# A decoder kernel on 8 NeuronCores: latent scores of the first pair set between the last key products, one GpSimd add for two, and copies that are waited for one by one

## The chip, the cores and the metric

The kernel runs on the eight cores of one Trainium2 chip. Every core holds 4 of the 32 sequences (64 tokens of 256 features each, so 256 tokens) and does all the work for them alone; nothing is exchanged between cores. The metric is the device time of one launch in microseconds (us) as the slowest core has it.

## What is computed

Two decoder layers follow each other, each with self attention, cross attention over a context of 64 tokens with 64 features, and a feed-forward part, with a layer norm after every one of the six. The change lies in the fifth part, the latent cross attention of the second layer:

```python
q_hk = (hidden_q @ Wq.T).reshape(Bv, Sv, H, K)
q_big = jnp.einsum('bshk,hkq->bshq', q_hk, w_kc_q)            # 16 heads, 192 wide
q_big = _apply_rope(q_big, sin_q[None, :, None, :], cos_q[None, :, None, :])
kv_r = _apply_rope(kv_c, sin_k[None], cos_k[None])
q_r = jnp.einsum('bshq,hqr->bhsr', q_big, W_qr)
k_r = jnp.einsum('bld,hdr->bhlr', kv_r, W_kr)
scores = jnp.einsum('bhsr,bhlr->bhsl', q_r, k_r)
attn = jax.nn.softmax(scores, axis=-1)
ctx_c = jnp.einsum('bhsl,bld->bhsd', attn, kv_r)
```

The rotation is `x * cos + _rotate_half(x) * sin`, where `_rotate_half` gives the two halves as `[-x2, x1]`.

## The kernel before

Tokens come in two tiles of 128, each a pair of sequences; `p` counts these pairs. Nothing is scheduled by a planner: every engine has its program written out in the order in which it runs, and engines wait for each other by semaphores. `wait_done(eng, sem, n)` waits until step n is done, `wait_freed(eng, sem, n, back)` until step n - back is done, so that a buffer is free.

Weights are folded beforehand, so that only two products are left for the queries of the latent attention. Both are made three times (high by high, high by low, low by high part), since each operand is held as a high part in a short format and its remainder. The work is cut into 4 units `u` of 4 heads. What follows is called the query stage (`query_pe`, `query_dve`, `query_pool`, `query_act`), and for unit `u` it is:

- **make** (TensorE, L1673): three tiles `t`, each of two halves of the 192 rotated features, 12 matmuls of 128x256 for a tile, so 36 for a unit, into PSUM banks 0 to 5, two for a tile.
- **multiply** (VectorE, L1720): a tile's two banks times (cos, sin) and then times (sin, cos), two instructions of 128x512, into four quarters of `turned`.
- **combine** (GpSimd, L1736 and L1737): quarter 0 minus quarter 1, quarter 2 plus quarter 3, two instructions of 128x256.
- **high** (ScalarE, L1752): the sum is written as the high part into `rotated`.
- **low** (VectorE, L1708): the sum minus its high part. In VectorE's order `low` of tile j stands behind `multiply` of tile j + 2.
- **key products** (TensorE, `to_keys`, L1688): two pairs of heads, 12 matmuls of 128x256 each, into banks 6 and 7. They give the "key queries", which meet the bare context and need no keys of their own. The first pair of a unit needs tiles 0 and 1, the second tiles 1 and 2.
- **copy** (ScalarE, L1759): each bank is copied into `qts`, entry `2u + pair` of 8. Semaphore `qry.out` counts these copies.

On TensorE the key products of unit `u` stand behind make of unit `u + 1`. The last ones, of unit 3, stand behind those of unit 2 with nothing between. On ScalarE the three `high` of unit `u + 1` stand ahead of the two copies of unit `u`. The key products of a unit wait at their start for both copies of the unit before.

Then comes the softmax stage (`soft_pe(latent)` and its fellows). For each pair `p` there are 32 matmuls of 64x64 (L804) for the scores: two sequences `b`, two halves `c` of the partitions, 8 entries of `qts`. In the trace such a matmul leaves two records, so a pair has 64. They wait for all 8 copies and stand behind a small matmul (L791) whose two columns the scores overwrite. The scores of pair 0 lie in banks 0 and 1. VectorE then takes the row maximum (L1052), subtracts it (L1059), ScalarE exponentiates (L982), VectorE sums (L1066) and scales (L1073). TensorE turns the result (L826), and so on to the output.

Of the kernel before, what the change touches and what calls it, by code (L numbers as in the profile page):

```python
# [11 lines left out]
ALU = mybir.AluOpType  # L12
ACT = mybir.ActivationFunctionType
# [9 lines left out]
P = 128  # L23
PAIRS = B // 2
TOK = B * S
KC = D // P
E, I = 8, 512
GT = min(512, TOK)
H1, QC, KV = 16, 192, 64
QH = QC // 2  # L30
# [40 lines left out]
def shape_tables():  # L71

    out = {}
    r = np.arange(P)
    out["ident"] = np.eye(P)
    col = np.arange(P)
    out["kvz_mask"] = np.concatenate([r[:, None] // 16 == col[None, :] // 16, r[:, None] // 16 == np.arange(8)[None, :]], 1)
    sin, cos = rope_tables(S, 16, False)
    sign = np.where(np.arange(16) < 8, -1.0, 1.0)
    out["cos16"], out["sin16"] = np.tile(cos, (2, 1)), np.tile(sin * sign, (2, 1))  # L80
    out["mask_g4"] = (r[:, None] % 64) // 16 == np.arange(4)
    out["mask_g8"] = (r[:, None] % 64) // 8 == np.arange(8)
    sin, cos = rope_tables(S, QC, True)
    rows = (np.arange(3)[None, :] * P + r[:, None]) % QH
    kinds = [cos[:, :QH], sin[:, :QH], sin[:, QH:], cos[:, QH:]]
    out["rope_q"] = np.stack([k.T[rows] for k in kinds], 1).reshape(P, -1)
    sin, cos = rope_tables(S, KV, True)
    sign = np.where(np.arange(KV) < KV // 2, -1.0, 1.0)
    out["cos64"], out["sin64"] = np.tile(cos, (2, 1)), np.tile(sin * sign, (2, 1))
    fold = [(0, 0), (1, 0), (1, 1), (2, 1)]  # L90
    out["mask_fold"] = np.stack([(t * P + r) // QH == 2 * p + h for t, p in fold for h in range(2)], 1)
    out["iota8"] = np.tile(np.arange(8), (P, 1))
    out["own_half"] = r[:, None] // 64 == np.arange(2)[None, :]
    out["negsq"] = np.full((P, 1), -0.5)
    return np.concatenate([np.asarray(out[n], np.float32).reshape(P, w) for n, w in TABLES], 1)
# [23 lines left out]
def wait_done(eng, sem, unit, times=1):  # L119

    eng.wait_ge(sem.sem, sem.base + (unit + 1) * times)


def wait_freed(eng, sem, unit, back, times=1):

    if isinstance(unit, int) and unit < back:
        return
    eng.wait_ge(sem.sem, sem.base + (unit + 1 - back) * times)
# [6 lines left out]
def decoder(nc, dram, out):  # L135

    with ExitStack() as ctx:
# [593 lines left out]
        def soft_pe(L):  # L731
# [46 lines left out]
            def scores(i, k):  # L778

                u, us, p, slot, a_unit = at(L, i, k)  # L780
                if L.kind == "latent":
                    pe.wait_ge(qry.out.sem, 8)
                    pe.wait_ge(key_turn.copied.sem, 1)
                else:
                    wait_done(pe, s.q, p)
                    wait_done(pe, s.kbd, p)
                    if L.kind == "self1":
                        wait_freed(pe, s.subbed, u, 1)
                if not L.masked:

                    pe.matmul(score_banks(L, u)[:, 0, 0:2], ident_bf[:, :], ident_bf[:, 0:2], start=True, stop=True)  # L791
                if L.masked:
                    for c in range(2):
                        pe.matmul(score_banks(L, u)[:, c, :], ident_bf[:, :], causal[:, :], start=True, stop=True)
                for b in range(2):
                    rb = slice(64 * b, 64 * b + 64)
                    for c in range(2):
                        rc = slice(64 * c, 64 * c + 64)
                        if L.kind == "self1":
                            mm = pe.matmul(ps[rb, c, :], qT[rc, slot, a_unit, rb], kbd[rc, slot, b * 512:(b + 1) * 512],  # L800
                                           start=True, stop=True)
                        elif L.kind == "latent":
                            for h in range(8):
                                mm = pe.matmul(score_banks(L, p)[rb, c, h * 64:(h + 1) * 64], qts[rc, h, p * P + 64 * b:p * P + 64 * b + 64],  # L804
                                               latent_k[rc, p, rb], start=True, stop=True)
                        else:
                            for a in range(2):
                                n = b if L.kind == "cross" else 2 * a + b
                                mm = pe.matmul(score_banks(L, u)[rb, c, a * 256:(a + 1) * 256], qT[rc, slot, a, rb],
                                               kbd[rc, slot, n * 256:(n + 1) * 256], start=False, stop=True,  # L810
                                               skip_group_check=True)
                mm.then_inc(s.scored.sem, 1)
# [839 lines left out]
        rotated = [t.rearrange("p (a n x t) -> p a n x t", a=2, n=3, x=2) for t in (big_r[:, 0:12 * GT], work_r[:, 4672:4672 + 12 * GT])]  # L1652
        rope_q = T.rope_q.rearrange("p (n t s) -> p n t s", n=4, t=3)

        def query_pe():

            pe = nc.tensor

            def make(i, k):

                u = 4 * i + k
                if k == 0:
                    pe.wait_ge(fold.act.sem, H1)
                    pe.wait_ge(fold.dve.sem, H1)
                    pe.wait_ge(fold.x_low.sem, fold.x_low.base + PAIRS)
                for t in range(3):
                    j = 3 * u + t
                    wait_freed(pe, qry.mult, j, 3)
                    for x in range(2):
                        for y, (a, b) in enumerate(PRODUCTS):  # L1670
                            for kc in range(KC):
                                at0 = x * H1 * QH + (3 * k + t) * P
                                mm = pe.matmul(ps[:, 2 * t + x, 0:GT], fold_q[:, a, kc, at0:at0 + P],  # L1673
                                               (x_high, XT_r)[b][:, kc, bass.ds(i * GT, GT)], start=y + kc == 0, stop=y + kc == 3)
                    mm.then_inc(qry.q.sem, 1)

            def to_keys(i, k):

                u = 4 * i + k
                wait_freed(pe, qry.out, u, 1, 2)  # L1680
                pe.wait_ge(fold.act.sem, H1 + 8 + 2 * k + 2)
                pe.wait_ge(fold.low.sem, fold.low.base + 2 * k + 2)
                for pair in range(2):
                    pe.wait_ge(qry.low.sem, qry.low.base + 3 * u + 2 + pair)
                    terms = [(x, m, t) for m, (t, q) in enumerate(TILE_PAIRS) if q == pair for x in range(2)]
                    for n, (x, m, t) in enumerate(terms):
                        for y, (a, b) in enumerate(PRODUCTS):
                            mm = pe.matmul(ps[:, 6 + pair, 0:GT], fold_s[a][:, k, x, m], rotated[k % 2][:, b, t, x], start=n + y == 0,  # L1688
                                           stop=n + y == 5)
                    mm.then_inc(qry.t.sem, 1)  # L1690

            pipelined(pe, TOK // GT, 4, [(make, 0), (to_keys, 1)])
# [32 lines left out]
        def query_pool():  # L1725

            pool = nc.gpsimd

            def combine(i, k):

                u = 4 * i + k
                for t in range(3):
                    j = 3 * u + t
                    b = t
                    wait_done(pool, qry.mult, j)
                    pool.tensor_tensor(turned[:, b, 0], turned[:, b, 0], turned[:, b, 1], ALU.subtract)  # L1736
                    pool.tensor_tensor(turned[:, b, 2], turned[:, b, 2], turned[:, b, 3], ALU.add).then_inc(qry.add.sem, 1)  # L1737

            pipelined(pool, TOK // GT, 4, [(combine, 0)])

        def query_act():

            act = nc.scalar

            def high(i, k):

                u = 4 * i + k
                for t in range(3):
                    b = t
                    wait_rotated_freed(act, u, t)  # L1750
                    wait_done(act, qry.add, 3 * u + t)
                    act.activation(rotated[u % 2][:, 0, t], turned[:, b, 0::2], ACT.Copy).then_inc(qry.high.sem, 1)  # L1752

            def copy(i, k):

                u = 4 * i + k
                for pair in range(2):
                    wait_done(act, qry.t, 2 * u + pair)
                    act.activation(qts[:, 2 * k + pair], ps[:, 6 + pair, 0:GT], ACT.Copy).then_inc(qry.out.sem, 1)  # L1759

            pipelined(act, TOK // GT, 4, [(high, 0), (copy, 1)])

        tern = sems("tern", "sums total mean inv scaled up down gs")
        ffn_raw = big[:, 12288:16384]
# [270 lines left out]
        def _(pe):  # L2035
# [13 lines left out]
            pe.wait_ge(ld.l1a.sem, 80)  # L2049
            soft_pe(grouped)  # L2050
            query_pe()
            pe.wait_ge(qry.out.sem, TOK // GT * 8)
            soft_pe(latent)
            ffn_pe()

# [126 lines left out]
```

## Time and profile before

| what | value |
|---|---|
| device time, three runs | 315.19, 315.56, 321.01 us, median 315.56 |
| profiled execution, its own time | 313.59 us |
| its span on the slowest core (core 2) | 311.8 us |
| spans of all cores | 308.9 to 311.8 us |
| TensorE busy | 246.4 us, 79% of the span |
| VectorE, ScalarE, GpSimd busy | 196.0, 131.1, 106.2 us |
| instructions | 4992 |

The span runs from the first to the last instruction of a core; the device time of the same execution is 1.8 us more. Busy times are sums over the whole span, and no engine is busy through all of it: which engine sets the pace changes from stage to stage.

### The profile page before, as it was taken

The numbers are of one execution on the slowest core, as the hardware profiler recorded it, in microseconds if no ns is written. First come the engines' busy times: TensorE is split into PE (matmuls) and PEld (weight loads), VectorE is DVE, ScalarE is ACT, GpSimd is POOL, SyncE is SP. The second block draws the span as 40 slices with busy tenths as digits, with TensorE's granted clock in tenths as the row PEclk, the third lists the DMA queues.
The fourth block names the chain that finished last, engine by engine and source line by source line (L and its number), as shares of the span: only waits on it lengthen the run. The fifth ranks groups of instructions, "written<-read, shape, count | busy, mean of one in ns | idle before, by whom it ended". The sixth has DMA issues, their size and how long they took to land.

```text
span 311.8 us, 4992 instructions; the slowest of 8 cores (308.9 to 311.8 us)
## 1 busy us (share of the span) xinstructions
PE 246.4 (79%) x1940; PEld 205.3 (66%) x1948; DVE 196.0 (63%) x383; ACT 131.1 (42%) x271; POOL 106.2 (34%) x108
## 2 busy tenths in 40 slices
PE   0566399598597899889995999899589995969883
PEld 0333146566487798888894767568389995937652
DVE  0068664784348997789884267886438871385753
ACT  0241064445374567844650338645232332134340
POOL 1070100400657856444630403007538771001100
PEclk9979779899879999999999799999659997999998
DMA  7999600000005653466944940000000000000000
GB/s 198 308 341 318 219 4 0 2 1 2 0 17 187 202 169 95 146 202 211 301 166 121 325 160 3 2 0 2 0 0 2 0 2 1 2 0 3 0 0 34
DMA packets 4007, 29.20 MB, mean 94 GB/s; under 512 B 656, under 2 KB 1424, under 8 KB 2192
## 3 DMA queue, kind: packets, MB, share of 16 engines
q1 hardware_dynamic: 3984, 28.89, 28.7%
q8 instruction: 15, 0.25, 0.3%
q14 instruction: 8, 0.07, 0.1%
HBM read 28.62 MB, written 0.26 MB: 93 GB/s over the span
## 4 chain that ended last, share of the span: by engine, by line
PE 43%; DVE 27%; issue 9%; ACT 8%; DMA 7%; POOL 4%; SPq 1%; POOLq 0%; DVEq 0%; ACTq 0%
PE ps L1368 6%; DVE big_r L1442 5%; PE ps L1673 4%; PE ps L904 4%; DMA small<-in_small 4%; PE ps L1688 3%; DMA big<-in_experts 3%; PE ps L755 3%; PE ps L865 2%; PE ps L1578 2%; DVE work L1720 2%; PE ps L1584 2%; PE ps L1383 2%; DVE mid_r L1476 2%; DVE work L1059 2%
## 5 line engine op out<-in xcount | busy, mean ns | idle before, releaser
L1368 PE MATMUL ps<-big_r,mid_r 128*128 128x256 f32 x384 | 51.5, 295 | 8.8 <-DVE mid_r L1476 7.1
L1368 PEld LDWEIGHTS ps<-big_r,mid_r 128*128 128x128 f32 x384 | 49.3, 201 | 10.8 <-DVE mid_r L1476 8.6
L236 POOL TENSOR_TENSOR stat<-stat,tables 128x2 f32<-128x2 f32 (+1 forms) x10 | 6.7, 675 | 101.1 <-DVE stat L229 66.3
L1476 POOL TENSOR_TENSOR mid_r<-big,mid_r 128x1024 fp32r<-128x1024 f32 x15 | 36.8, 2468 | 10.4 <-ACT mid_r L1471 10.4
L1442 DVE TENSOR_TENSOR big_r<-work,big_r 128x256 fp32r<-128x256 f32 x32 | 39.3, 1234 | 0.9 <-ACT big_r L1420 0.3
L1471 ACT ACTIVATE mid_r<-big 128x1024 fp32r<-128x1024 f32 x24 | 25.2, 1052 | 1.3 <-DMA big<-in_experts 1.3
L1383 PE MATMUL ps<-mid_r,big_r 128*128 128x256 f32 x192 | 24.2, 283 | 0.0
L1383 PEld LDWEIGHTS ps<-mid_r,big_r 128*128 128x128 f32 x192 | 23.6, 192 | 0.0
L1439 DVE TENSOR_TENSOR work<-work,ps 128x256 f32<-128x256 f32 x32 | 13.3, 417 | 13.2 <-ACT work L1415 9.7
L1420 ACT ACTIVATE big_r<-work 128x256 fp32r<-128x256 f32 x32 | 13.3, 415 | 19.2 <-DVE work L1439 19.0
L1720 DVE TENSOR_TENSOR work<-ps,tables 128x512 f32<-128x512 f32 x24 | 15.5, 686 | 8.1 <-PE ps L1673 7.4
L1052 DVE TENSOR_REDUCE scores_max<-ps 128x16 f32<-128x1024 f32 x10 | 12.2, 1221 | 12.8 <-PE ps L804 8.5
L1673 PE MATMUL ps<-x_high,mid_r 128*128 128x256 f32 x96 | 17.8, 308 | 1.1 <-DVE XT_r L312 1.1
L1673 PEld LDWEIGHTS ps<-x_high,mid_r 128*128 128x128 f32 x96 | 15.3, 217 | 1.5 <-issue 1.5
L982 ACT ACTIVATE work<-work 128x1024 f32<-128x1024 f32 x10 | 10.6, 1056 | 13.5 <-DVE work L1059 13.5
L1628 DVE TENSOR_TENSOR mid_r<-ps,mid_r 128x384 fp32r<-128x384 f32 x16 | 8.7, 556 | 11.9 <-ACT mid_r L1614 11.8
L1415 ACT ACTIVATE work<-ps 128x256 f32<-128x256 f32 x32 | 12.1, 379 | 9.5 <-PE ps L1368 8.9
L1736 POOL TENSOR_TENSOR work<-work 128x256 f32<-128x256 f32 x12 | 12.6, 1052 | 9.2 <-DVE work L1720 9.2
L729 PE MATMUL ps<-causal,ident_bf 128*128 128x512 bf16 x58 | 15.2, 380 | 0.5 <-issue 0.2
L1578 PE MATMUL ps<-big 128*128 128x192 f32 x64 | 14.2, 361 | 1.7 <-DVE mid_r L1628 1.7
L1578 PEld LDWEIGHTS ps<-big 128*128 128x128 f32 x64 | 11.1, 205 | 4.3 <-DVE mid_r L1628 4.2
L382 PE MATMUL ps<-XT,big 128*128 128x128 f32 x16 | 4.0, 429 | 11.4 <-DMA tables<-in_tables 11.4
(234 smaller groups left out, 498.2 us busy)
## 6 DMA issues: line engine op xcount, KB each, us to landing
big<-in_experts SPq DMA_DIRECT2D x8, 1536.0 KB, 7.9
big<-in_latent SPq DMA_DIRECT2D x2, 2048.0 KB, 15.4
big<-in_latent SPq DMA_DIRECT2D x1, 2560.0 KB, 10.9
big<-in_ffn SPq DMA_DIRECT2D x1, 2048.0 KB, 20.6
big<-in_early SPq DMA_DIRECT2D x1, 1544.0 KB, 16.0
big<-in_latent SPq DMA_DIRECT2D x1, 1536.0 KB, 9.9
small<-in_small SPq DMA_DIRECT2D x1, 964.5 KB, 12.2
big<-in_early SPq DMA_DIRECT2D x1, 768.0 KB, 6.1
```

Of the source, the lines that this page charges most:

```text
L729: nc.tensor.matmul(ps[:, bank, :], ident_bf[:, :], causal[:, :], start=True, stop=True)
L1368: mm = pe.matmul(ps[:, 2 * n + m % 2, 0:GT], w[:, kc * I + m * P:kc * I + (m + 1) * P], x_parts[:, b, kc, c * GT:(c + 1) * GT], start=y + ...
L1383: mm = pe.matmul(ps[:, 4 + t, 0:D], hidden[:, us, a, m, t * P:(t + 1) * P], expert[slot][b].down[:, m * D:(m + 1) * D], start=m + y == 0, ...
L1420: act.activation(hidden[:, us, 0, m - 1], h_full[:, (m - 1) % 2], ACT.Copy).then_inc(moe.h_high.sem, 1)
L1439: dve.tensor_tensor(h_full[:, m % 2], silu[:, m % 2], ps[:, 2 + m % 2, 0:GT], ALU.mult).then_inc(moe.h.sem, 1)
L1442: dve.tensor_tensor(hidden[:, us, 1, m - 1], h_full[:, (m - 1) % 2], hidden[:, us, 0, m - 1].bitcast(F32), ALU.subtract).then_inc(moe.h_lo ...
L1471: nc.scalar.activation(piece_of(w_parts[e % 2][:, 0], n), piece_of(raw[e % 2], n), ACT.Copy).then_inc(moe.w_high.sem, 1)
L1476: eng.tensor_tensor(piece_of(w_parts[e % 2][:, 1], n), piece_of(raw[e % 2], n), piece_of(w_parts[e % 2][:, 0], n).bitcast(F32), ALU.subtra ...
L1578: mm = pe.matmul(bank[:, kc * QC:(kc + 1) * QC], lw.wq[:, at0 * D + kc * P:at0 * D + (kc + 1) * P], lw.wkcq[:, at0 * QC:(at0 + 1) * QC], s ...
L1673: mm = pe.matmul(ps[:, 2 * t + x, 0:GT], fold_q[:, a, kc, at0:at0 + P], (x_high, XT_r)[b][:, kc, bass.ds(i * GT, GT)], start=y + kc == 0, ...
L1720: ins = dve.tensor_tensor(turned[:, t, 2 * n:2 * n + 2].rearrange("p x (b s) -> p x b s", s=S), halves_in, table, ALU.mult)
L1736: pool.tensor_tensor(turned[:, b, 0], turned[:, b, 0], turned[:, b, 1], ALU.subtract)
```

## The change

The table of sines is stored with its sign, so that GpSimd adds both halves of a tile in one instruction where it had a subtraction and an addition. The scores of pair 0 are no longer made in one piece after the query stage. Those of entries 0 to 3 of `qts` stand on TensorE between the key products of unit 2 and those of unit 3; the rest (4 and 5, then 6, then 7) stand behind those of unit 3, each group waiting only for the copies that it reads. The scores of pair 1 stay behind them. The small matmul ahead of each pair's scores is gone. Each half of the key products now waits for the copy of its own bank in place of both, and ScalarE has the copies of the unit before between its `high` steps: after tile 1 the first, after tile 2 the second.

```diff
-    kinds = [cos[:, :QH], sin[:, :QH], sin[:, QH:], cos[:, QH:]]
+    kinds = [cos[:, :QH], -sin[:, :QH], sin[:, QH:], cos[:, QH:]]
...
                 if L.kind == "latent":
-                    pe.wait_ge(qry.out.sem, 8)
-                    pe.wait_ge(key_turn.copied.sem, 1)
+                    if p == 0:
+                        for copied, heads in ((6, (4, 5)), (7, (6,)), (8, (7,))):
+                            pe.wait_ge(qry.out.sem, copied)
+                            mm = latent_scores_pe(p, heads)
+                    else:
+                        mm = latent_scores_pe(p, range(8))
+                    mm.then_inc(s.scored.sem, 1)
+                    return
...
+        def latent_scores_pe(p, heads):
+
+            banks = score_banks(latent, p)
+            for b in range(2):
+                rb = slice(64 * b, 64 * b + 64)
+                for c in range(2):
+                    rc = slice(64 * c, 64 * c + 64)
+                    for h in heads:
+                        mm = nc.tensor.matmul(banks[rb, c, h * 64:(h + 1) * 64], qts[rc, h, p * P + 64 * b:p * P + 64 * b + 64],
+                                              latent_k[rc, p, rb], start=True, stop=True)
+            return mm
...
             def to_keys(i, k):
 
                 u = 4 * i + k
-                wait_freed(pe, qry.out, u, 1, 2)
+                if k == 3:
+                    pe.wait_ge(qry.out.sem, 4)
+                    pe.wait_ge(qry.mult.sem, 3 * u + 1)
+                    pe.wait_ge(key_turn.copied.sem, 1)
+                    latent_scores_pe(0, range(4))
...
                 for pair in range(2):
+                    if u:
+                        pe.wait_ge(qry.out.sem, 2 * (u - 1) + pair + 1)
...
-                    pool.tensor_tensor(turned[:, b, 0], turned[:, b, 0], turned[:, b, 1], ALU.subtract)
-                    pool.tensor_tensor(turned[:, b, 2], turned[:, b, 2], turned[:, b, 3], ALU.add).then_inc(qry.add.sem, 1)
+                    pool.tensor_tensor(turned[:, b, 0::2], turned[:, b, 0::2], turned[:, b, 1::2], ALU.add).then_inc(qry.add.sem, 1)
...
-            pipelined(act, TOK // GT, 4, [(high, 0), (copy, 1)])
+            for u in range(4):
+                high(u, 0)
+                high(u, 1)
+                if u:
+                    copy(u - 1, 0)
+                high(u, 2)
+                if u:
+                    copy(u - 1, 1)
+            for pair in range(2):
+                copy(3, pair)
...
             query_pe()
-            pe.wait_ge(qry.out.sem, TOK // GT * 8)
             soft_pe(latent)
```

On TensorE, at the end of the query stage, this stands before the change. L1688 are key products (those that read `big_r` are unit 2's, those that read `work_r` unit 3's), L804 scores, L791 the small matmul, L729 filler matmuls; `qry_out` is the count of copies, `lin_qk` that of `low`:

```order
L1688 MATMUL ps<-work_r,big_r 128x256 [waits lin_low,lin_qk,fold_act,qry_out]
L1688 MATMUL ps<-work_r,big_r 128x256 x11
L1688 MATMUL ps<-work_r,big_r 128x256 [waits lin_qk]
L1688 MATMUL ps<-work_r,big_r 128x256 x11
L791 MATMUL ps<-ident_bf 128x2 [waits key_turn_copied,qry_out]
L804 MATMUL ps<-latent_k,qts 64x64 x32
L791 MATMUL ps<-ident_bf 128x2 [waits key_turn_copied,qry_out]
L804 MATMUL ps<-latent_k,qts 64x64 x32
```

And this after it, where the key products are L1707 and the scores L1664:

```order
L1707 MATMUL ps<-big_r 128x256 x11
L1664 MATMUL ps<-latent_k,qts 64x64 [waits key_turn_copied,qry_mult,qry_out]
L1664 MATMUL ps<-latent_k,qts 64x64 x15
L1707 MATMUL ps<-work_r,big_r 128x256 [waits qry_out,lin_qk,lin_low,fold_act]
L1707 MATMUL ps<-work_r,big_r 128x256 x11
L1707 MATMUL ps<-work_r,big_r 128x256 [waits lin_qk,qry_out]
L1707 MATMUL ps<-work_r,big_r 128x256 x11
L1664 MATMUL ps<-latent_k,qts 64x64 [waits qry_out]
L1664 MATMUL ps<-latent_k,qts 64x64 x7
L1664 MATMUL ps<-latent_k,qts 64x64 [waits qry_out]
L1664 MATMUL ps<-latent_k,qts 64x64 x3
L1664 MATMUL ps<-latent_k,qts 64x64 [waits qry_out]
L1664 MATMUL ps<-latent_k,qts 64x64 x35
```

Sixteen of pair 0's 32 scores now stand between the two units' key products, the other sixteen behind them in groups of 8, 4 and 4, with pair 1's 32 following directly.

On ScalarE, for units 1 to 3, this stands before. L1752 is `high` (into `work_r` for odd units, `big_r` for even ones), L1759 the copy into `qts`:

```order
L1752 ACTIVATE big_r<-work 128x512 [waits qry_add,qry_t] x3
L1759 ACTIVATE qts<-ps 128x256 [waits qry_t] x2
L1752 ACTIVATE work_r<-work 128x512 [waits qry_add,qry_t] x3
L1759 ACTIVATE qts<-ps 128x256 [waits qry_t] x4
```

And this after it, where `high` is L1767 and the copy L1772:

```order
L1767 ACTIVATE big_r<-work 128x512 [waits qry_add,qry_t] x2
L1772 ACTIVATE qts<-ps 128x256 [waits qry_t]
L1767 ACTIVATE big_r<-work 128x512 [waits qry_add,qry_t]
L1772 ACTIVATE qts<-ps 128x256 [waits qry_t]
L1767 ACTIVATE work_r<-work 128x512 [waits qry_add,qry_t] x2
L1772 ACTIVATE qts<-ps 128x256 [waits qry_t]
L1767 ACTIVATE work_r<-work 128x512 [waits qry_add,qry_t]
L1772 ACTIVATE qts<-ps 128x256 [waits qry_t] x3
```

Between the two copies of a unit stands now the next unit's third `high`: the first copy moved ahead of the next unit's third `high`; the second copy stays behind it.

## Rows read from the trace of the kernel before

**Rows 1.** Spans and mean granted clock of two cores, the slowest and the next.

```profile
core 0: 311.2 us, clock 0.925
...
core 2: 311.8 us, clock 0.929
```

**Rows 2.** Chain that ended last, 256 to 269 us: start, us, what.

```profile
256.37 1.10 POOL work L1736
257.47 1.14 POOL work L1737
...
258.69 0.63 ACT work_r L1752
...
259.92 4.64 PE ps L1688 x24
...
264.58 0.39 ACT qts L1759
...
265.06 0.16 PE ps L791
265.23 3.35 PE ps L804 x64
...
268.60 1.24 DVE scores_max L1052
```

**Rows 3.** TensorE in time, 253.5 to 269 us; in brackets the idle time before.

```profile
253.66 3.04 PE L1688 MATMUL ps<-big_r 128*128 128x256 f32 x24
259.92 4.62 PE L1688 MATMUL ps<-work_r,big_r 128*128 128x256 f32 x24 [3.22 <-ACT qts L1759]
...
265.15 3.40 PE L804 MATMUL ps<-latent_k,qts 64*64 64x64 f32 x64
```

**Rows 4.** Stretches: length, busy PE, PEld, DVE, ACT, POOL, granted clock, DMA.

```profile
256.70:259.90 3.20, 0.00 (x1) 0.00 (x0) 1.66 (x3) 1.40 (x4) 1.90 (x2) 1.00 0.01 3
259.90:264.60 4.70, 4.62 (x24) 4.37 (x24) 0.22 (x1) 0.41 (x2) 0.00 (x0) 0.64 0.00 0
...
272.00:292.00 20.00, 16.04 (x98) 12.04 (x100) 14.00 (x27) 7.16 (x12) 0.88 (x1) 1.00 0.00 1
```

**Rows 5.** Line 804: ns minimum/median/maximum, first and last start, form.

```profile
L804 PE MATMUL ps<-latent_k,qts x128: 218/218/267, 265.2 to 271.8; 64*64 64x64 f32 x128
```

**Rows 6.** VectorE in time, 254 to 260 us.

```profile
255.00 1.29 DVE L1720 TENSOR_TENSOR work<-ps,tables 128x512 f32<-128x512 f32 x2
256.20 1.81 DVE L1708 TENSOR_TENSOR work_r<-work,work_r 128x512 fp32r<-128x512 f32 x2
259.42 0.69 DVE L1708 TENSOR_TENSOR work_r<-work,work_r 128x512 fp32r<-128x512 f32 x1 [1.41 <-ACT work_r L1752]
```

**Rows 7.** GpSimd in time, 254.3 to 260 us.

```profile
255.45 0.75 POOL L1737 TENSOR_TENSOR work<-work 128x256 f32<-128x256 f32 x1
256.37 1.10 POOL L1736 TENSOR_TENSOR work<-work 128x256 f32<-128x256 f32 x1 [0.17 <-DVE work L1720]
257.43 1.17 POOL L1737 TENSOR_TENSOR work<-work 128x256 f32<-128x256 f32 x1
```

**Rows 8.** ScalarE in time, 251 to 265 us.

```profile
256.29 0.63 ACT L1752 ACTIVATE work_r<-work 128x512 fp32r<-128x512 f32 x1 [1.36 <-POOL work L1737]
...
259.23 0.64 ACT L1759 ACTIVATE qts<-ps 128x256 f32<-128x256 f32 x2
```

**Rows 9.** GpSimd by shape: busy us, mean ns of one, idle before.

```profile
L1635 POOL TENSOR_TENSOR big_r<-big,big_r 128x512 fp32r<-128x512 f32 x8 | 9.9, 1266 | 1.9 <-ACT big_r L1610 1.8
```

**Rows 10.** TensorE in time, 201 to 207 us.

```profile
200.73 0.33 PE L880 MATMUL ps<-tables,head_out 128*128 128x128 f32 x1
200.99 1.11 PE L865 MATMUL ps<-work 128*64 128x18 f32 x32
```

**Rows 11.** Last key products on core 0 and on core 5.

```profile
258.49 5.49 PE L1688 MATMUL ps<-work_r,big_r 128*128 128x256 f32 x24 [3.22 <-ACT qts L1759]
...
259.24 4.37 PE L1688 MATMUL ps<-work_r,big_r 128*128 128x256 f32 x24 [3.21 <-ACT qts L1759]
```

More of the change, by code:

```diff
@@ L781, in scores @@
                 if L.kind == "latent":
-                    pe.wait_ge(qry.out.sem, 8)
-                    pe.wait_ge(key_turn.copied.sem, 1)
[L784 to L788, printed above, removed]
+                    if p == 0:
[6 more added lines that the diff above has]
+                    return
+                wait_done(pe, s.q, p)
+                wait_done(pe, s.kbd, p)
+                if L.kind == "self1":
+                    wait_freed(pe, s.subbed, u, 1)
                 if not L.masked:
@@ L801, in scores @@
                                            start=True, stop=True)
[L802 to L805, printed above, removed]
                         else:
@@ L1743, in query_act, with high, copy @@
             act = nc.scalar
[L1745 to L1759, printed above, removed]
-            pipelined(act, TOK // GT, 4, [(high, 0), (copy, 1)])
+            def high(u, t):
+                wait_rotated_freed(act, u, t)
+                wait_done(act, qry.add, 3 * u + t)
+                act.activation(rotated[u % 2][:, 0, t], turned[:, t, 0::2], ACT.Copy).then_inc(qry.high.sem, 1)
+            def copy(u, pair):
+                wait_done(act, qry.t, 2 * u + pair)
+                act.activation(qts[:, 2 * u + pair], ps[:, 6 + pair, 0:GT], ACT.Copy).then_inc(qry.out.sem, 1)
+            for u in range(4):
[8 more added lines that the diff above has]
+                copy(3, pair)
         tern = sems("tern", "sums total mean inv scaled up down gs")
```

## The prediction

> **What bounds the kernel now.** I read the spans of the cores first: the slowest is core 2 with 311.8 us, core 0 has 311.2 [rows 1], and the profiled execution took 313.59 us, 1.97 us (0.6%) under the median of 315.56 us. Then I read the chain of waits on core 2, since only what lies on it can move the end. From 256.7 to 268.6 us it shows what this change touches [rows 2]: GpSimd subtracts and adds for the last tile, ScalarE writes the high part and then the two copies of unit 2, TensorE makes the last key products, ScalarE copies them, TensorE makes the scores, and VectorE takes the maximum at 268.60. The timeline of TensorE gives the same stretch from its side: the key products of unit 2 end at 253.66 + 3.04 = 256.70, then 3.22 us idle until the copies are done, 4.62 us for the last key products where the ones before took 3.04, a gap, and 3.40 us for 64 records of scores [rows 3]. From 256.70 to 268.60 that is 11.90 us, which the change rearranges. The third view is the granted clock: full while TensorE idles, 0.64 in the mean over the last key products, full again afterwards [rows 4]. So the idle time is paid twice, once as itself and once as key products partly at 1.2 GHz.
>
> **The change, part by part.**
>
> *Half of pair 0's scores ahead of the last key products.* They need the copies of units 0 and 1, the keys, and banks 0 and 1, which the multiply of unit 3's tile 0 leaves. VectorE's order puts that multiply before those of tiles 1 and 2, and the last of these ran at 255.00 to 256.29 [rows 6]. So nothing holds them when TensorE arrives. 64 records took 3.40 us, 0.053 us each [rows 3], so 32 take 1.70 us.
>
> *A switch between whole and quarter tiles, twice more than before.* The nearest row is a change from 128*128 to 128*64 matmuls: the record of 0.33 us at 200.73 is followed by the first one of the other form at 200.99, 0.26 us later [rows 10]; key products follow each other every 0.13 us (3.04 over 24 [rows 3]), so a switch costs 0.13 us or a little more, which I take as 0.15. I charge one of the two at full price, 0.15 us, as the other stands where the copy's wait stood; ends 0 and 0.3 us. The Trainium skill, TensorEngine Tiling (Array Packing), Key Properties, says that a change of tiling mode, not only of tile, drains the engine, which speaks against putting scores between key products. The row agrees that there is a price, and that it is a tenth of a microsecond or so; the sum would lose 0.3 us at most by it.
>
> *The last key products.* Their first half needs `low` of tile 1, the copy of bank 6, and TensorE itself. `low` of tiles 0 and 1 are the two records that end at 256.20 + 1.81 = 258.01 [rows 6]. ScalarE is free after its `high` at 256.29 + 0.63 = 256.92 [rows 8]; a copy is half of the 0.64 for two [rows 8], so bank 6 is free at about 257.3. TensorE is free last, at 256.70 + 1.70 + 0.15 = 258.55. So the 3.22 us idle go, and the scores fill 1.70 of them. The second half starts 1.52 us later, at 260.07, if `low` of tile 2 is done.
>
> *GpSimd's one addition.* The multiply of tile 2 ends at 256.29 and GpSimd starts at 256.37 [rows 6, 7]. A tensor-tensor of 128x512 took 1.27 us in the mean of eight [rows 9]. Two of 128x256 show what does: 0.75 us alone, but 1.10 and 1.17 beside VectorE's `low` [rows 6, 7]. So I take 1.27 + 0.35 = 1.62, with ends 1.27 and the 2.24 of the two together [rows 2]. Then 0.1 + 0.63 us of `high` and 0.1 + 0.69 us of `low` [rows 2, 6]: ready at 259.5, ends 259.2 and 260.1. TensorE comes at 260.07, so the addition is hidden at either end, and the second copy, after `high` on ScalarE, is done near 259.1. Hence the combined addition and its table, which looks like the gain of the list, is worth nothing by itself here: the cover is the 1.70 us of scores and 1.52 us of key products. Earlier in the stage TensorE or VectorE sets the pace, with GpSimd waiting for VectorE, as the 0.17 us before 256.37 show [rows 7], so there too I cost it at nothing. The Trainium skill, GPSIMD Engine Reference, has GpSimd's SBUF interfaces shared with VectorE, with contention for VectorE instructions with two SBUF inputs, which `low` is. The trace agrees with 1.10 against 0.75 us; without contention the second half would be ready 0.35 us sooner, and the sum would be the same.
>
> *The clock.* Nothing over about 0.3 us of idle time is left between 256.7 and the end of the scores, so the last key products should run as those before did: 3.04 us in place of 4.62, 1.58 us less [rows 3]. That scores of 64x64 hold the clock up as well as large matmuls is not shown here for a block between key products; what the rows do show is full clock from 272 us on, after two pairs of 3.40 us of such scores [rows 3, 4].
>
> *The other half of the scores.* 4 and 5 wait for copies of unit 2, long done; 6 for the copy of the first half, 1.5 us old when TensorE comes to it; 7 for the last copy, 0.4 us after the last key product [rows 2] and behind 12 of these 16 matmuls, 1.3 us. So the wait from the end of the key products, 264.56, to 265.06, 0.5 us, and the small matmul of 0.1 us go [rows 2], and 1.70 us of scores remain.
>
> *Sum on core 2.* 1.70 + 0.15 + 3.04 + 1.70 = 6.6 us where 11.90 were: 5.3 us less, maximum at 263.3. The pieces: 3.22 idle less 1.70 and 0.15 that now stand in it gives 1.37; 1.58 clock; 0.62 for the wait and the small matmul; 1.70 of scores gone from behind. What is late next is VectorE's chain, maximum, subtraction, exponent, sum: it hangs on that maximum alone, and everything after it shifts along. Pair 1's scores follow pair 0's directly, as now.
>
> *Other cores.* The idle time before the last key products is the same 3.22 us, but these took 5.49 us on core 0 and 4.37 on core 5, the ends of the eight cores [rows 11]. Their gains would be 6.2 and 5.1 us. In the profiled execution core 2 stays the slowest: 313.59 - 5.3 = 308.3 us. In another execution the slowest core may be one of either kind, so I take 5.5 us: 315.56 - 5.5 = **310.1 us**, 1.7% less.
>
> **Rivals.**
>
> *A. Past 2%.* The slowest core of most executions is one with the expensive key products, as core 0: 6.2 us, plus up to 0.3 us where switches cost nothing, 309.2 us and a little less. For it: 5.49 stands on the core that is slowest but one. Against: the slowest core here has 4.62.
>
> *B. The clock falls nevertheless*, because quarter tiles count for little; then the key products cost what they do now, on core 2 1.58 us: gain 3.7, 311.8 us. Against it is the full clock after the scores [rows 4].
>
> *C. Slower.* The new groups of 2 and 1 matmuls in a quarter lose their overlap. A record of scores starts 0.053 us after the one before though each lasts 0.218 us [rows 3, 5]; if small groups exposed it, 64 of them would take 64 x 0.165 = 10.6 us more, and the time would be 315.56 - 5.5 + 10.6 = 320.7 us. It decides from 5.3 / 64 = 0.083 us more for each. Against it: the loop goes through the quarters in the present kernel as well, without a gap, and 1.11 us for 32 records that change sides of the array are 0.03 us each [rows 10].
>
> *D. Nothing moves*, because the end hangs on something else once this is shortened. The chain speaks against it, which in this stretch holds no transfer and runs from one of these steps to the next [rows 2]; 315.6 us.
>
> **Chances.** Forecast, 309.4 to 311.2 us: 0.62. A 0.2, B 0.1, C 0.03, D 0.05. The bounds of the unknown costs (0.15 us of switching either way, 0.2 us of `low`, 5.1 to 6.2 us by core) with 0.5 us of scatter in a median give 308.8 to 311.2; taking in B and half of A's far side, the range is 308.4 to 312.2 us. A measurement of this kernel can tell about 2% from no change, which is 309.25 us: faster by over 2% is A and a sliver of the forecast, 0.24; within 2% 0.74, with C, whose 320.7 is 1.6% slower, and D; slower by over 2% 0.02, a C that is worse than its price.
>
> **What would show it.** In the changed kernel TensorE should stand still for less than 0.3 us between the key products of unit 2 and the end of the scores; 32 score records of about 1.7 us between key products; the last key products at 3.0 to 3.1 us with the clock at 1; GpSimd's addition 1.3 to 1.7 us; from the end of unit 2's key products to VectorE's maximum 6.6 us against 11.90. I would be wrong if key products wait for `low` of tile 2 by much, if the score block is far over 1.7 us, or if the clock falls within 256 to 264 us.

## The result, and the profile after

The changed kernel takes **308.23 us** (median of 5 runs, 307.45 to 313.01), the kernel before, run beside it, 315.87 us. The ratio is **0.9766, 95% interval 0.9733 to 0.9799**: 7.4 us less, with 6.4 to 8.4 in the interval. In a second set (experiment 5) the ratio was 0.9776 (0.9731 to 0.9822). I had forecast 310.1 us, 5.5 us less, in a range that began at 308.4, just above the measured median. Direction and mechanism held; the size was too small, and steps inside the mechanism were wrong. The profiled execution took 308.0 us with a span of 306.2, against 313.59 and 311.8 before. In some executions of every kernel the cores of one die ran at a lower clock; the ratios leave out the executions that this slowed most, and the table below leaves out such cores (mean granted clock 0.88 to 0.90), at most two in a profile, whose stretch differs by 0.3 us at most.

The spans of the cores, slowest, next and fastest; before, the slowest was core 2 with 311.8 [rows 1]:

```profile
core 0: 306.2 us, clock 0.935
core 1: 305.6 us, clock 0.924
...
core 6: 302.3 us, clock 0.945
```

TensorE in time on core 0, the answer to [rows 3]. L1707 are the key products, L1664 the scores:

```profile
253.95 3.04 PE L1707 MATMUL ps<-big_r 128*128 128x256 f32 x24
256.92 1.54 PE L1664 MATMUL ps<-latent_k,qts 64*64 64x64 f32 x32
259.00 3.11 PE L1707 MATMUL ps<-work_r,big_r 128*128 128x256 f32 x24 [0.54 <-DVE work_r L1727]
262.04 4.06 PE L1664 MATMUL ps<-latent_k,qts 64*64 64x64 f32 x96
```

Unit 2's key products end at 253.95 + 3.04 = 256.99. Sixteen scores (32 records) follow at once, then 0.54 us of idle time for a low part on VectorE, the last key products in 3.11 us, and all other scores with no idle time that the row shows. VectorE's maximum comes at 262.99. I call the time from the end of unit 2's key products to this maximum **the stretch**: 6.00 us here, 11.90 us on core 2 before. It is a good yardstick, because it hardly scatters: 5.98 to 6.00 us on all eight cores.

Three stretches with the granted clock (the number behind POOL's), the answer to [rows 4]:

```profile
256.99:259.00 2.01, 1.47 (x34) 1.36 (x33) 1.86 (x2) 0.95 (x4) 1.31 (x1) 1.00 0.00 0
259.00:262.10 3.10, 3.10 (x28) 2.97 (x29) 0.69 (x1) 0.68 (x3) 0.00 (x0) 1.00 0.01 3
262.10:266.10 4.00, 4.00 (x97) 3.85 (x98) 2.45 (x2) 0.98 (x2) 0.00 (x0) 1.00 0.02 4
```

The clock is full throughout, where it was 0.64 over the last key products. The three engines that feed TensorE, VectorE first (L1739 multiply, L1727 low part, L1053 maximum), answering to [rows 6]:

```profile
255.29 1.29 DVE L1739 TENSOR_TENSOR work<-ps,tables 128x512 f32<-128x512 f32 x2
256.50 2.36 DVE L1727 TENSOR_TENSOR work_r<-work,work_r 128x512 fp32r<-128x512 f32 x2
259.13 0.69 DVE L1727 TENSOR_TENSOR work_r<-work,work_r 128x512 fp32r<-128x512 f32 x1 [0.28 <-ACT work_r L1767]
262.99 1.22 DVE L1053 TENSOR_REDUCE scores_max<-ps 128x16 f32<-128x1024 f32 x1 [3.17 <-PE ps L1664]
```

GpSimd (L1755, the one addition, for tiles 1 and 2 of the last unit), answering to [rows 7]:

```profile
254.67 1.67 POOL L1755 TENSOR_TENSOR work<-work 128x512 f32<-128x512 f32 x1 [0.31 <-DVE work L1739]
256.66 1.65 POOL L1755 TENSOR_TENSOR work<-work 128x512 f32<-128x512 f32 x1 [0.32 <-DVE work L1739]
```

ScalarE (L1772 copies into `qts`, L1767 high part), answering to [rows 8]:

```profile
256.97 0.36 ACT L1772 ACTIVATE qts<-ps 128x256 f32<-128x256 f32 x1
258.39 0.63 ACT L1767 ACTIVATE work_r<-work 128x512 fp32r<-128x512 f32 x1 [1.06 <-POOL work L1755]
...
262.14 0.38 ACT L1772 ACTIVATE qts<-ps 128x256 f32<-128x256 f32 x1 [1.05 <-PE ps L1707]
```

And the chain of waits through it, the answer to [rows 2]. GpSimd and ScalarE have left it between 256.6 and 263; it now runs over two low parts:

```profile
256.58 0.54 DVE work_r L1727
257.12 0.04 issue
257.16 1.70 DVE work_r L1727
258.86 0.14 issue
259.00 3.11 PE ps L1707 x24
262.11 0.86 PE ps L1664 x32
...
262.99 1.24 DVE scores_max L1053
```

The second of the two low parts stands there with 1.70 us. Undisturbed it takes 0.68. That is the new wait. After the key products the profile puts the chain on the scores, but the last copy runs from 262.14 to 262.52, and four of the sixteen scores need it: in the trace their first record starts at 262.58. So of the last 0.89 us some 0.4 are the last copy, with the other twelve scores under it, and the rest the last four scores.

### The profile page after: what moved, and what is told of

The parts are those of the page before. It is cut to its first block, busy times and chain, and to the rows that moved or that the text cites. A ratio compares the mean times of both kernels' runs of the same rounds, so it can differ in the third digit from the quotient of the medians.

```text
span 306.2 us, 4978 instructions; the slowest of 8 cores (302.3 to 306.2 us)
## 1 busy us (share of the span) xinstructions
PE 243.1 (79%) x1938; PEld 203.0 (66%) x1946; DVE 195.4 (64%) x383; ACT 130.7 (43%) x271; POOL 104.1 (34%) x96
## 4 chain that ended last, share of the span: by engine, by line
PE 42%; DVE 26%; ACT 9%; issue 8%; DMA 7%; SPq 6%; POOL 2%; POOLq 0%; DVEq 0%; ACTq 0%
PE ps L1369 9%; DMA big<-in_ffn 7%; DVE big_r L1443 5%; SPq L2013 4%; PE ps L905 4%; PE ps L755 3%; DVE work L1739 3%; PE ps L1384 3%; PE ps L866 2%; PE ps L1686 2%; PE ps L1579 2%; PE ps L1585 2%; DVE work L1440 2%; DVE mid_r L1477 2%; PE ps L729 2%
## 5 line engine op out<-in xcount | busy, mean ns | idle before, releaser
L1369 PE MATMUL ps<-big_r,mid_r 128*128 128x256 f32 x384 | 52.8, 300 | 7.2 <-DVE mid_r L1477 6.3
L1369 PEld LDWEIGHTS ps<-big_r,mid_r 128*128 128x128 f32 x384 | 50.7, 207 | 9.1 <-DVE mid_r L1477 7.5
L1443 DVE TENSOR_TENSOR big_r<-work,big_r 128x256 fp32r<-128x256 f32 x32 | 38.0, 1191 | 0.9 <-ACT big_r L1421 0.2
L1755 POOL TENSOR_TENSOR work<-work 128x512 f32<-128x512 f32 x12 | 19.3, 1605 | 9.5 <-DVE work L1739 9.3
L1739 DVE TENSOR_TENSOR work<-ps,tables 128x512 f32<-128x512 f32 x24 | 15.5, 686 | 6.8 <-PE ps L1686 6.0
L1686 PE MATMUL ps<-x_high,mid_r 128*128 128x256 f32 x96 | 16.9, 296 | 1.1 <-DVE XT_r L312 1.1
L1053 DVE TENSOR_REDUCE scores_max<-ps 128x16 f32<-128x1024 f32 x10 | 12.2, 1221 | 7.4 <-PE ps L810 3.9
L729 PE MATMUL ps<-causal,ident_bf 128*128 128x512 bf16 x58 | 15.2, 380 | 0.5 <-issue 0.2
L1686 PEld LDWEIGHTS ps<-x_high,mid_r 128*128 128x128 f32 x96 | 14.3, 204 | 1.5 <-issue 1.5
L1579 PE MATMUL ps<-big 128*128 128x192 f32 x64 | 13.0, 348 | 2.7 <-DVE mid_r L1629 2.7
L827 PEld LDWEIGHTS ps<-tables,work 128*128 128x128 f32 x80 | 8.9, 141 | 7.8 <-ACT work L983 3.5
L827 PE MATMUL ps<-tables,work 128*128 128x128 f32 x80 | 10.7, 277 | 4.1 <-ACT work L983 2.2
```

The costliest lines, as they stand in the source:

```text
L729: nc.tensor.matmul(ps[:, bank, :], ident_bf[:, :], causal[:, :], start=True, stop=True)
L827: mm = pe.transpose(ps[:, 2 + half, n * P:(n + 1) * P], sd[:, us, (4 * half + n) * P:(4 * half + n + 1) * P], T.ident)
L1369: mm = pe.matmul(ps[:, 2 * n + m % 2, 0:GT], w[:, kc * I + m * P:kc * I + (m + 1) * P], x_parts[:, b, kc, c * GT:(c + 1) * GT], start=y + ...
L1443: dve.tensor_tensor(hidden[:, us, 1, m - 1], h_full[:, (m - 1) % 2], hidden[:, us, 0, m - 1].bitcast(F32), ALU.subtract).then_inc(moe.h_lo ...
L1579: mm = pe.matmul(bank[:, kc * QC:(kc + 1) * QC], lw.wq[:, at0 * D + kc * P:at0 * D + (kc + 1) * P], lw.wkcq[:, at0 * QC:(at0 + 1) * QC], s ...
L1739: ins = dve.tensor_tensor(turned[:, t, 2 * n:2 * n + 2].rearrange("p x (b s) -> p x b s", s=S), halves_in, table, ALU.mult)
```

## The experiments

The stretch is given for each; it is worked out for every core from the timelines, as above. "Gap" runs from the end of unit 2's key products to the start of the last ones, whatever stands in it, and "then" from the end of the last ones to the maximum. Before, it was 11.64 to 12.80 us, mean 12.28: 3.22 us of gap everywhere, 4.37 to 5.49 of key products, 4.05 to 4.10 from their end to the maximum.

| kernel | gap | key products | then | stretch (us) |
|---|---|---|---|---|
| before | 3.22 | 4.37 to 5.49 | 4.07 | 12.28 in the mean |
| 8, one addition only | 2.63 | 3.13 or 4.64 | 4.06 | 9.81 or 11.32 |
| 2, filler only | 3.22 | 3.14 | 4.06 | 10.41 |
| 4, copies only | 1.46 | 3.77 | 4.02 | 9.26 |
| 3, scores only | 3.22 | 3.13, once 4.63 | 0.89 | 7.24, once 8.74 |
| 1, changed with two additions | 1.47 | 3.77 | 0.89 | 6.13 |
| changed | 2.00 | 3.11 | 0.89 | 6.00 |
| 6, changed, quarters alternate | 2.00 | 3.10 | 0.89 | 6.00 |
| 7, changed, last addition on VectorE | 1.66 | 3.11 | 0.89 | 5.66 |

**Experiment 1: two additions in the changed kernel.**

```diff
-    kinds = [cos[:, :QH], -sin[:, :QH], sin[:, QH:], cos[:, QH:]]
+    kinds = [cos[:, :QH], sin[:, :QH], sin[:, QH:], cos[:, QH:]]
...
-                    pool.tensor_tensor(turned[:, b, 0::2], turned[:, b, 0::2], turned[:, b, 1::2], ALU.add).then_inc(qry.add.sem, 1)
+                    pool.tensor_tensor(turned[:, b, 0], turned[:, b, 0], turned[:, b, 1], ALU.subtract)
+                    pool.tensor_tensor(turned[:, b, 2], turned[:, b, 2], turned[:, b, 3], ALU.add).then_inc(qry.add.sem, 1)
```

> The changed kernel with GpSimd's two instructions of 128x256 (subtract, add) and the unsigned sine table put back; all else as changed. Port theory: while GpSimd's instruction runs, VectorE's low part, which reads two SBUF operands, does not advance. With one long add the low part of tile 1 of the last unit ends 0.55 us after the add; with two short instructions it ends between them, about 0.8 us earlier, so TensorE no longer stands 0.54 us ahead of the last key products, but the low part of tile 2 comes later by some 0.5 us. Stretch from the end of unit 2's key products to VectorE's maximum: 5.5 to 5.8 us where the changed kernel has 6.0; time 0 to 0.4 us shorter. Rival theory (the merged add is a part of the gain): the stretch grows to 6.3 us or more and the time by 0.3 us or more.

Measured on core 0, TensorE, then GpSimd, then VectorE's three low parts, then two of ScalarE's copies, the second of unit 2 and the first of unit 3:

```profile
255.58 1.54 PE L1664 MATMUL ps<-latent_k,qts 64*64 64x64 f32 x32
257.12 1.67 PE L1707 MATMUL ps<-work_r,big_r 128*128 128x256 f32 x12
259.22 1.67 PE L1707 MATMUL ps<-work_r,big_r 128*128 128x256 f32 x12 [0.44 <-ACT qts L1773]
260.82 4.06 PE L1664 MATMUL ps<-latent_k,qts 64*64 64x64 f32 x96
```

```profile
255.32 1.10 POOL L1755 TENSOR_TENSOR work<-work 128x256 f32<-128x256 f32 x1 [0.18 <-DVE work L1739]
256.39 1.17 POOL L1756 TENSOR_TENSOR work<-work 128x256 f32<-128x256 f32 x1
```

```profile
255.16 1.82 DVE L1727 TENSOR_TENSOR work_r<-work,work_r 128x512 fp32r<-128x512 f32 x2
258.38 0.69 DVE L1727 TENSOR_TENSOR work_r<-work,work_r 128x512 fp32r<-128x512 f32 x1 [1.41 <-ACT work_r L1768]
```

```profile
258.19 0.36 ACT L1773 ACTIVATE qts<-ps 128x256 f32<-128x256 f32 x1
258.82 0.38 ACT L1773 ACTIVATE qts<-ps 128x256 f32<-128x256 f32 x1 [0.27 <-PE ps L1707]
```

Both low parts moved as expected, the sum did not. With two short instructions the low part of tile 1 ends at 255.16 + 1.82 = 256.98, in time, and TensorE goes from the scores to the first half of the key products with no idle time. But GpSimd's two instructions end 2.24 us after the first one's start, where the one addition took 1.65, and the low part of tile 2 ends 0.59 us later than in the changed kernel: 3.42 us after unit 2's key products, where it was 2.83. That holds up the second half by 0.44 us. The TensorE row names a copy as the releaser, but that name is inferred and here it is wrong: the copy at 258.82 is that of the half just made, which the second half doesn't wait for. What it does wait for is unit 2's second copy, done at 258.55, and the low part of tile 2, done at 258.38 + 0.69 = 259.07, which is 0.15 us ahead of its start, as the low part of tile 1 was 0.14 us ahead in the changed kernel (258.86 and 259.00). The stretch is 6.13 us, 0.13 more than with one addition, where I expected 0.2 to 0.5 less. The time, ratio 0.9882 (0.9813 to 0.995) from three executions, can't tell 0.13 us; the six cores of the table have spans of 304.5 to 307.2 us in this profile, against 302.3 to 306.2 in the changed kernel's.

**Experiment 2: the clock alone.** The kernel before, and in its `to_keys`:

```diff
                 u = 4 * i + k
+                if k == 3:
+                    pe.wait_ge(qry.mult.sem, 3 * u + 1)
+                    keep_warm(0, 15)
                 wait_freed(pe, qry.out, u, 1, 2)
```

> The kernel before with 15 filler matmuls of 128x512 (into bank 0, whose contents are overwritten later) in the 3.2 us in which TensorE idles ahead of the last key products; nothing else moved. Clock theory: the last key products take 3.04 us in place of 4.4 to 5.5, and nothing else changes, so the stretch from unit 2's key products to VectorE's maximum falls from 11.6 to 12.8 us to 10.3 us on every core and the time by 1.5 to 2.5 us. Rival theory (the low clock has another cause than the idle time): the key products stay at 4.4 to 5.5 us, time within 0.3 us of before.

```profile
254.60 3.41 PE L729 MATMUL ps<-causal,ident_bf 128*128 128x512 bf16 x15
257.98 3.14 PE L1691 MATMUL ps<-work_r,big_r 128*128 128x256 f32 x24
```

L729 are the fillers, L1691 the last key products: 3.14 us, on all eight cores, with the wait for the copies as long as ever. So the idle time causes the low clock, and that costs 1.2 to 2.4 us of key products by core, 1.87 in the mean (12.28 - 10.41). Ratio 0.993 (0.9871 to 0.9988), from four of twelve executions; the median of all twelve was 317.08 us beside 316.89 of before, so it is the profile that shows this, and the time only allows it.

**Experiment 3: the scores alone.** The kernel before with `latent_scores_pe`, its call between the key products and its three groups behind them, as the change has them, with the small matmuls gone; copies, their waits and GpSimd as before.

> The kernel before with pair 0's scores divided as in the change (entries 0 to 3 ahead of the last key products, 4 to 7 behind them in three groups); copies, their waits and GpSimd's two instructions as before. TensorE still waits for both copies, which stand behind the last high part: key products start 3.2 us after those of unit 2 end, 1.5 us of it filled by scores. If half-filled idle time holds the clock, they take 3.1 us and the scores behind them 0.9 us more: stretch 7.3 us, time 4.3 to 5.5 us shorter than before. If it doesn't hold, the stretch is 8.7 to 9.8 us.

```profile
255.50 1.54 PE L1664 MATMUL ps<-latent_k,qts 64*64 64x64 f32 x32
258.79 3.13 PE L1706 MATMUL ps<-work_r,big_r 128*128 128x256 f32 x24 [1.76 <-ACT qts L1777]
261.86 4.06 PE L1664 MATMUL ps<-latent_k,qts 64*64 64x64 f32 x96
```

Gap 3.22, key products (L1706) 3.13, then 0.89: 7.24 us, as expected, on seven cores. On core 3 the clock fell all the same, behind 1.76 us of idle time:

```profile
258.95 4.63 PE L1706 MATMUL ps<-work_r,big_r 128*128 128x256 f32 x24 [1.76 <-ACT qts L1777]
```

Ratio 0.9871 (0.9814 to 0.9928), 4.1 us less, from four executions.

**Experiment 4: the copies alone.** The changed kernel with two additions, with pair 0's scores in one piece at the end, behind all copies, and with the small matmul ahead of each pair's scores put back. Of its edit this is the part that takes the scores out of the gap:

```diff
-                if k == 3:
-                    pe.wait_ge(qry.out.sem, 4)
-                    pe.wait_ge(qry.mult.sem, 3 * u + 1)
-                    pe.wait_ge(key_turn.copied.sem, 1)
-                    latent_scores_pe(0, range(4))
```

> The kernel before with ScalarE's copies between its high parts and each half of the key products waiting for its own copy; scores in one piece at the end, GpSimd's two instructions as before. The last key products then wait for the low part of tile 1 in place of the copies: they start 1.4 to 1.5 us after those of unit 2 end, take 3.1 us with the clock up, then 0.5 us wait for the last copy and 3.5 us of scores: stretch 8.6 us, time 3 to 4 us shorter than before. Rival: if the gain came from the scores' place alone, this kernel is within 1 us of before.

```profile
259.52 1.66 PE L1700 MATMUL ps<-work_r,big_r 128*128 128x256 f32 x12 [1.46 <-DVE work_r L1720]
261.62 1.67 PE L1700 MATMUL ps<-work_r,big_r 128*128 128x256 f32 x12 [0.45 <-ACT qts L1766]
...
263.88 3.40 PE L1662 MATMUL ps<-latent_k,qts 64*64 64x64 f32 x64
```

L1700 are the key products, L1662 the scores. The gap is the expected 1.46 us; the second half waits 0.45 us more, which I had left out, so 9.26 us in place of 8.6. Here too the row names the copy of the half just made, and the wait is for the low part of tile 2, as core 6 shows, where that copy comes earlier:

```profile
258.97 1.87 PE L1700 MATMUL ps<-work_r,big_r 128*128 128x256 f32 x12 [0.24 <-DVE work_r L1720]
```

The median was 314.89 us against 316.89 of before, and there is no ratio for it; 3.02 us of stretch are what the profile shows.

**Experiment 5: the changed kernel again**, beside the next three and the kernel before, with no edit.

> The changed kernel as it is, timed beside the kernel before and the others of this set. Core theory: the gain is what each core gains between the end of unit 2's key products and VectorE's maximum (5.6 to 6.8 us in the two profiles, mean 6.3) and nothing elsewhere, and the slowest core of an execution of before tends to be one whose last key products ran wholly at the low clock. Then the mean over the cores' spans falls by 6.3 us (within 0.5) and the time by 6.3 to 7.0. Rival: something outside this stretch became faster too; then the mean span falls by 7 us or more.

Median 308.58 us against 315.23, ratio 0.9776. The stretch is 6.0 us again on all cores. The runs list each core's span. Over the executions in which every core had a mean clock above 0.90 the mean span falls from 311.07 (11 executions) to 304.85 us (6), 6.2 us, and the slowest core lies 2.05 us above that mean before and 1.70 us after. So nothing outside the stretch is needed: it gives 12.28 - 6.00 = 6.28 us a core, and the slowest core gains some 0.35 us more. That this is because the key products no longer differ between cores fits, but no run tests it. Together these are 6.6 us, within the intervals of both ratios (6.4 to 8.4 and 5.6 to 8.5 us); what the 7.4 us of the first set have beyond them, no run explains.

**Experiment 6: quarters alternate.**

```diff
-            for b in range(2):
-                rb = slice(64 * b, 64 * b + 64)
-                for c in range(2):
-                    rc = slice(64 * c, 64 * c + 64)
-                    for h in heads:
+            for h in heads:
+                for b in range(2):
+                    rb = slice(64 * b, 64 * b + 64)
+                    for c in range(2):
+                        rc = slice(64 * c, 64 * c + 64)
```

> The changed kernel with the loop over the entries outermost, so that the scores' matmuls change their quarter of the array each time; the same matmuls otherwise. Overlap theory: 32 records between the key products take 1.54 us with four entries a quarter and 0.86 us behind them with one or two a quarter; one a quarter should take 0.9 to 1.1 us, and pair 1's 64 records 1.7 to 2.0 in place of 3.2. The stretch stays at 6.0 us, as TensorE waits for the low part of tile 1 and then for the last copy: time the same within 0.3 us. Rival (rival C of the prediction): changing the quarter costs overlap, the 32 records take 3 us or more and the stretch grows by 1 us.

```profile
257.87 0.69 PE L1664 MATMUL ps<-latent_k,qts 64*64 64x64 f32 x32
259.95 3.10 PE L1707 MATMUL ps<-work_r,big_r 128*128 128x256 f32 x24 [1.38 <-DVE work_r L1727]
262.98 1.82 PE L1664 MATMUL ps<-latent_k,qts 64*64 64x64 f32 x96
```

The same 32 records take 0.69 us in place of 1.54, and the 96 behind them 1.82 in place of 4.06: 2.2 times as fast, and faster than the 0.9 to 1.1 us that I expected. TensorE then waits 1.38 us for the low part where it waited 0.54, and the stretch stays at 6.00 us. The scores are not what bounds any more: ahead of the key products it is the low part, and behind them the last copy, since the 0.89 us there didn't change either. Its time (five runs, 308.18 to 328.68, median 312.12) tells nothing.

**Experiment 7: the last addition on VectorE**, behind its multiply; GpSimd skips it.

```diff
                     ins.then_inc(qry.mult.sem, 1)
+                    if j == steps_of_query - 1:
+                        wait_done(dve, qry.mult, j)
+                        wait_done(dve, qry.add, j - 1)
+                        dve.tensor_tensor(turned[:, t, 0::2], turned[:, t, 0::2], turned[:, t, 1::2], ALU.add).then_inc(qry.add.sem, 1)
```

> The changed kernel with the twelfth and last addition done by VectorE, right behind its multiply, in place of GpSimd. Port theory: with no GpSimd instruction running, the low part of tile 1 takes 0.68 us instead of 1.7 and ends 2.0 to 2.1 us after the multiply (with the addition's 0.69 ahead of it); TensorE starts the last key products 1.5 to 1.6 us after unit 2's, and their second half waits for nothing: stretch 5.5 us, time 0.5 us shorter than the changed kernel. Rival (the 1.7 us are VectorE's own, for instance a wait for ScalarE): the low part still takes over 1 us and the stretch is 6.0 us or more.

VectorE (L1744 is the addition), then TensorE, on core 7:

```profile
257.22 0.69 DVE L1744 TENSOR_TENSOR work<-work 128x512 f32<-128x512 f32 x1
257.83 1.89 DVE L1727 TENSOR_TENSOR work_r<-work,work_r 128x512 fp32r<-128x512 f32 x3
```

```profile
257.52 1.54 PE L1664 MATMUL ps<-latent_k,qts 64*64 64x64 f32 x32
259.26 3.11 PE L1707 MATMUL ps<-work_r,big_r 128*128 128x256 f32 x24 [0.20 <-DVE work_r L1727]
```

With GpSimd silent the three low parts take 1.89 us together, 0.63 each. The gap falls from 2.00 to 1.66 us, the stretch to 5.66 us. I had said 5.5: three instructions in a row end 0.1 us later than I worked out. Median 308.15 us, ratio to before 0.9763 (0.9716 to 0.9811), beside 308.58 of the changed kernel in the same set: shorter by the profile, not to be told apart by time.

**Experiment 8: the one addition alone** in the kernel before (table and GpSimd line of the change).

> The kernel before with only the combined addition and its signed table. Both theories of the stage: the key products wait for the copies behind the last high part, which comes 0.3 us earlier (one instruction of 1.65 us for 1.10 and 1.17), so the idle time falls from 3.2 to 2.9 us and the stretch by 0.3 us plus or minus what the clock takes; time within 0.5 us of before. If the combined addition mattered through the other eleven tiles, the time falls by over 1 us.

The last key products on core 0 and on core 1:

```profile
257.43 3.13 PE L1688 MATMUL ps<-work_r,big_r 128*128 128x256 f32 x24 [2.63 <-ACT qts L1758]
```

```profile
260.74 4.63 PE L1688 MATMUL ps<-work_r,big_r 128*128 128x256 f32 x24 [2.63 <-ACT qts L1758]
```

The copies come 0.59 us earlier, not 0.3 (1.10 + 1.17 - 1.65, the expectation's own numbers, is 0.62), and on two of eight cores that was enough for the clock to hold. In the mean over the cores the stretch is 10.94 us, 1.34 less than before: 0.59 of wait, and 0.73 of key products, which took 4.26 us in the mean where they had taken 4.99. Ratio 0.9953 (0.9915 to 0.9992), about 1.5 us. So the combined addition, with nothing else, is worth more than I had granted it, part of it through the clock.

## Why the prediction was right in direction and too small

- **What bounds the kernel**: right. The stretch from 256.7 to 268.6 us held the gain; the mean core gains 6.28 us in it and 6.2 us in all (experiment 5).
- **Scores ahead of the last key products**: right; they start as unit 2's end. The block of 32 takes 1.47 us of TensorE's time from that end (256.99 to 258.46), where I had 1.70 and 0.15 for a switch of tiles. With four entries in a row the scores run faster than the 0.053 us a record that I took from eight in a row, and no run shows a price for the switch.
- **"TensorE is free last", the last key products start with it**: wrong. I took the low part of tile 1 from the trace of before, 258.01, and didn't ask what the longer addition does to it. It ends at 258.86 in the profile after, and TensorE waits 0.54 us. That is more than the 0.3 us that I had named as the limit. I had added the 0.35 us by which GpSimd is held up, and not what GpSimd does to VectorE. In the profile after the addition ends at 256.66 + 1.65 = 258.31, the low part 0.55 us later; before, GpSimd's first instruction ended at 257.47 and the low part 0.54 us later. Experiment 7 takes the GpSimd instruction away and the 1.7 us with it. The Trainium skill, SBUF — State Buffer, section "SBUF: two separate sides", has the port pair that GpSimd shares with VectorE instructions of two SBUF inputs as an exclusive lock, held for a whole instruction. By that rule the loser is not slowed, it stands still until the other is done, and the trace agrees: those 0.54 and 0.55 us are the same behind an instruction of 1.10 and one of 1.65 us.
- **The combined addition is worth nothing by itself**: near enough in this kernel (0.13 us, experiment 1), wrong as a general statement: 0.59 us and some of the clock in the old order (experiment 8). In the changed kernel its two effects nearly cancel: the low part of tile 1 comes later, that of tile 2 earlier. Earlier in the stage it is worth nothing, as I had costed it: the key products of units 1 and 2 start 7.15 us apart before (core 2, 246.51 and 253.66) and after (core 0, 246.80 and 253.95).
- **The clock**: right, and tested alone (experiment 2). I took 1.58 us from core 2; the mean over the cores is 1.87.
- **The other half of the scores**: the largest mis-sized term. I took 0.053 us a record from the rows, 1.70 us. It is 0.89 us to the maximum. The rows of before show the pace with eight entries in a quarter; the groups of two and one change quarter more often, and experiment 6 shows that this is what makes them fast. Rival C had the sign of this wrong. And the wait for the last copy, which I had counted as gone behind 1.3 us of scores, is still there: the twelve scores ahead of it all start within 0.4 us, so the copy (to 262.52) sets when the last four start. Making the scores faster can't shorten this end any more, as experiment 6 shows.
- **The sum**: 6.00 us where I had 6.6, so 5.9 us less on core 2 and not 5.3. From there to the time I took 5.5 us, near the gain of the profile's slowest core, when the mean over the cores was the sounder start: by my own terms that is 5.3 + 0.37 = 5.7, by the measured ones 6.28, and the slowest core gains some 0.35 us besides. In the profiled execution of before, 2 us under its median, the slowest core was one with cheaper key products than the mean (4.62 against 4.99 us).
- **Rival A**, past 2%, to which I had given 0.2, is what happened, with the mechanism that I gave it (cores such as core 0) and the faster scores on top. B, C and D did not occur in the changed kernel; B's fall of the clock came once, in experiment 3, behind 1.76 us of idle time.

## What to carry to other kernels

Moving work that is ready into an idle gap pays three times if the gap is long enough to lower TensorE's clock: the gap, the work that no longer stands at the end, and the clock behind it; and the last can be had alone with fillers (1.9 us here). When GpSimd and VectorE both read two operands from SBUF, as here, VectorE's ended 0.54 to 0.55 us after the GpSimd instruction that it met, whether that took 1.10 or 1.65 us, so joining two instructions helps the engine that issues them and can delay the other. Where a row names the releaser of a wait, check it against what the program waits for: in experiments 1 and 4 the named copy was not even among the conditions. Work out a gain for every core, from the view of all cores, before it is turned into a time: here the slowest core of one execution understated it.

## What the runs showed of the hardware

- Scores of 64x64 on quarters of the array run 2.2 times as fast when each goes to another quarter than the one before: 32 records in 0.69 us against 1.54 with four entries in a row, and 64 in 3.40 us with eight in a row. A record lasts 0.218 us in the median in either order.
- An idle time of 3.2 us ahead of the last key products lowered the clock on all eight cores of the profile before; 2.63 us did so on six of eight (experiment 8), 1.76 us on one of eight (experiment 3), 1.46 and 1.38 us on none of the six cores of the table (experiments 4 and 6), 0.54 us on none. Each count is from one profile.
- VectorE's low part ends 0.54 to 0.55 us after the GpSimd instruction that it meets, whether that lasts 1.10 or 1.65 us.
